# Squares, their sum, clamp and power ahead of the products on three engines

## The chip, the cores and the metric

The kernel runs on one core of one Trainium2 chip. Its metric is the device time of one execution in microseconds (us). The core's engines work through queues of their own, each in its order, and meet at semaphores: TensorE (PE in the profile, its weight loads PEld) for matrix products, VectorE (DVE), ScalarE (ACT), GpSimd (POOL) and SyncE (SP), which only issues transfers here.

## The reference

The input is x of 8 batches x 512 positions x 128 channels in float32. First comes a causal attention with 16 heads of 8 channels, a residual and a layer norm. Then follow six layers, each a windowed attention and a gated feed-forward part, both added to the stream, and a last layer norm. The part that this change touches is how each of the six layers prepares its queries and keys:

```python
qkv = x @ Wqkv                                  # x: shifted stream; 16 heads of 64
q = l2norm(q) * qs                              # t / max(norm(t), 1e-12)
k = l2norm(k) * ksc
q = q * cos * scale + rotate_half(q) * sin * scale
k = k * cos * inv + rotate_half(k) * sin * inv
out = local_attention(q, k, v)                  # blocks of 32, this one and the one before
```

Each head of 64 numbers is thus divided by its own length, multiplied by a scale, and rotated by a cosine and a sine that depend on the position.

## The kernel before

The program has three stages: the first attention, the layer loop, and the last layer norm. The change lies in the layer loop. It has 6 layers x 8 batches x 8 units = 384 steps, written out one after another for each engine. A unit is a block of 128 positions (`j`, four of them) and one half of the heads (`hf`, 8 of 16). The function `step(n)` exists once per engine and lists what this engine does in step n, and this hand-written order is the order of its queue. It is pipelined over steps: in step n an engine works on the projection and rotation of unit n, on the scores of unit n-1, on the weighted sums of n-2 and on the turned result of n-3. Between these, at numbered spots, `ff(n, spot)` places a share of the feed-forward part and of the output projection of one or two batches earlier, so that one batch's feed-forward part spreads over 11 steps.

For unit n, queries and keys of 8 heads (128 positions x 1024 numbers) go this way; names are those of the profile's rows:

- TensorE projects them into two banks of PSUM (L1067, `proj_done`).
- ScalarE copies them to `raw` (L524) and writes their squares to `sq` (L527). Ahead of both, in most steps, it computes the exponentials `pr` of unit n-2 (L511), which need VectorE's `sm`. raw may be overwritten once the sine and cosine products of unit n-1 have read it, sq once its sum has been taken.
- GpSimd multiplies raw by a table of signed sines into `qs_` (L394, "the sine product"). VectorE multiplies raw by a table of cosines into `qc` (L747, "the cosine product"). `raw`, `sq`, `qc` and `qs_` are quarters of one tile, so the rows show all of them as heads_qk.
- VectorE sums the squares of each head into the 16 columns of `ss` (L754, "red"), GpSimd clamps them from below into `cl` (L402) and raises them to the power -1/2 into `rn` (L405).
- VectorE adds the swapped halves of `qs_` to `qc` (L762, "the add") and multiplies by `rn` into `qkr` (L789, "the normalization").
- In step n+1 TensorE turns qkr, ScalarE copies it, and TensorE computes the scores; in step n+1 VectorE takes their maxima `mx` (L770) and subtracts them into `sm` (L774); in step n+2 it sums the exponentials (`lsum`, L730), takes the reciprocal (`rl`, L733) and scales the weighted sum into `on` (L782).

VectorE's order in a step is: feed-forward at spot 0; lsum and reciprocal of unit n-2; the cosine product and red of unit n; feed-forward at spot 1; the add of unit n; feed-forward at spot 2; mx and sm of unit n-1; on of unit n-2; the normalization of unit n. In the last of every 8 steps (`late`) lsum and reciprocal stand behind red. GpSimd's order is: in one step of 8 the power of the feed-forward norm (`frs`, L387); the sine product; the clamp; the power; and once a layer the next layer's table.

Spots that matter here: at spot 0 stand the additions to the stream (L815, L816, L847, L849), the normed input `fxn` (L837) and one gated product (L798); at spot 1 stand `fd` (L822) and the diagonal `fdg` (L831); at spot 2 two more gated products.

Of the kernel before, what the change touches and what calls it, by code (L numbers as in the profile page):

```python
# [23 lines left out]
ALU = mybir.AluOpType  # L24
ACT = mybir.ActivationFunctionType
AX = mybir.AxisListType
# [88 lines left out]
def need(eng, sem, value):  # L115

    if isinstance(value, int) and value <= 0:
        return
    eng.wait_ge(sem, value)  # L119


def build(nc, x, wq1_d, wk1_d, wv1_d, wqkv_d, qs_d, ks_d, wo_d, lng_d, lnb_d, w1_d, b1_d, w2_d, b2_d,
          rot_d, masks_d, ident_d, parts_d, out):
    with ExitStack() as ctx:
        def sb(name, shape, dt=F32):
            return ctx.enter_context(nc.sbuf_tensor(name, shape, dt))

        def sem(name):
# [12 lines left out]
        neghalf = sb("neghalf", [P, H])  # L141
# [39 lines left out]
        sq, raw, qc, qs_ = (heads_qk[:, i * 2 * HH * D:(i + 1) * 2 * HH * D].rearrange("p (h d) -> p h d", d=D)  # L181
                              for i in range(4))
        kz = heads_qk[:].bitcast(F16).rearrange("p (g r t) -> p g r t", g=G1, r=GH)
        ss = sb("ss", [P, 2 * HH])
        cl = sb("cl", [P, 2 * HH])
        rn = sb("rn", [P, 2 * HH])
# [25 lines left out]
        QK, VB, KB, SB_, F1, OB, FB = banks[:, 0:2, :], banks[:, 2, :], banks[:, 3, :], banks[:, 4, :], \  # L212
# [21 lines left out]
        proj_done, v_done, raw_done, sq_done, v_copied = sem("proj_done"), sem("v_done"), sem("raw_done"), sem("sq_done"), sem("v_copied")  # L234
        vwin_in = (sem("vwin_in_even"), sem("vwin_in_odd"))
        red_done, clamp_done, rn_done, cos_done, sin_done, add_done, norm_done, tab_done = (
            sem("red_done"), sem("clamp_done"), sem("rn_done"), sem("cos_done"), sem("sin_done"), sem("add_done"), sem("norm_done"),
            sem("tab_done"))
# [118 lines left out]
        def _(pool):  # L357
# [23 lines left out]
            def step(n):  # L381
                l, b, it, u, hf, j = unit_of(n)
                for f, v in feeds(n):
                    if v == 5:
                        pool.wait_ge(fv_done, f + 1)
                        need(pool, dg_done, f)
                        pool.tensor_tensor(frs[:], fv[:], neghalf[:, 0:NT], ALU.pow).then_inc(frs_done, 1)  # L387
                if n >= N:
                    return

                pool.wait_ge(raw_done, n + 1)
                pool.wait_ge(tab_done, l + 1)
                need(pool, add_done, n)
                pool.tensor_tensor(qs_.rearrange("p (a h) d -> p a h d", a=2),  # L394
                                   raw.rearrange("p (a h) d -> p a h d", a=2),
                                   tab[:, l % 2, 2 * j + 1, :].rearrange("p (a o d) -> p a o d", a=2, o=1)
                                   .broadcast_to([P, 2, HH, D]),
                                   ALU.mult).then_inc(sin_done, 1)

                pool.wait_ge(red_done, n + 1)  # L400
                need(pool, rn_done, n)
                pool.tensor_scalar(cl[:], ss[:], 1e-24, None, ALU.max).then_inc(clamp_done, 1)  # L402
                pool.wait_ge(clamp_done, n + 1)
                need(pool, norm_done, n)
                pool.tensor_tensor(rn[:], cl[:], neghalf[:], ALU.pow).then_inc(rn_done, 1)  # L405
                if l + 1 < DEPTH and b == 1 and u == 6:
                    make_table(l + 1)

# [9 lines left out]
            for n in range(N + LAG):  # L418
                step(n)
# [6 lines left out]
        def _(act):  # L426
# [86 lines left out]
            def step(n):  # L513
# [5 lines left out]
                if n < N:  # L519

                    act.wait_ge(proj_done, n + 1)
                    need(act, sin_done, n)
                    need(act, cos_done, n)
                    nc.scalar.activation(raw.rearrange("p h d -> p (h d)"), QK.rearrange("p a n -> p (a n)"),  # L524
                                         ACT.Copy).then_inc(raw_done, 1)
                    need(act, red_done, n)
                    nc.scalar.activation(sq.rearrange("p h d -> p (h d)"), QK.rearrange("p a n -> p (a n)"),  # L527
                                         ACT.Square).then_inc(sq_done, 1)
                if 0 <= m3 < N:

                    it3, hf3, j3 = m3 // UNITS, m3 % UNITS // NT, m3 % NT
# [70 lines left out]
        def _(dve):  # L602
# [132 lines left out]
            def step(n):  # L735
# [5 lines left out]
                    sums(m2)  # L741
                if n < N:

                    dve.wait_ge(raw_done, n + 1)
                    dve.wait_ge(tab_done, l + 1)
                    need(dve, norm_done, n)
                    nc.vector.tensor_tensor(qc.rearrange("p (a h) d -> p a h d", a=2),  # L747
                                            raw.rearrange("p (a h) d -> p a h d", a=2),
                                            tab[:, l % 2, 2 * j, :].rearrange("p (a o d) -> p a o d", a=2, o=1)
                                            .broadcast_to([P, 2, HH, D]),  # L750
                                            ALU.mult).then_inc(cos_done, 1)
                    dve.wait_ge(sq_done, n + 1)
                    need(dve, clamp_done, n)
                    nc.vector.tensor_reduce(ss[:], sq, AX.X, ALU.add).then_inc(red_done, 1)  # L754
                if 0 <= m2 < N and late:
                    sums(m2)
                ff(n, 1)
# [509 lines left out]
```

## Time and profile before

| | us |
|---|---|
| median of 3 runs | 4609.78 (4605.73 to 4610.02) |
| the profiled execution, its own time | 4613.13 |
| its span in the profile | 4611.3 |
| VectorE busy | 3919.5 (85%) |
| ScalarE busy | 2961.0 (64%) |
| GpSimd busy | 2696.8 (58%) |
| TensorE busy, matrix products | 4105.2 (89%) |

The table gives sums over the whole span, so stages with different limits are mixed in it. The first attention takes some 590 us, the layer loop nearly all the rest. A row of the timeline gives the start of an instruction from the span's start, its length, and in brackets how long its engine had stood idle before it and what ended this. An instruction can be long because it works or because it is held up; the rows do not tell which, and one compares it with others of its kind.

### The profile page before, as it was taken

What the parts mean: (1) busy time and instruction counts of PE and PEld (TensorE: products, weight loads), DVE (VectorE), ACT (ScalarE), POOL (GpSimd) and SP (SyncE); (2) the same over time, 40 slices, a digit from 0 to 9 for tenths busy, and PEclk for the clock granted to TensorE, in tenths of its full rate; (3) what the DMA queues carried; (4) which work ended last, traced back from release to release, by engine and by line L of the source; (5) the groups of instructions that cost most, each with busy time, mean ns of one, the idle gap of its engine ahead of it and who ended that gap; (6) DMA issues with size and microseconds to landing.
All of it is one profiled execution on the core that took longest, in us unless ns stands there. A gap on an engine that the chain in (4) does not pass through costs nothing.

```text
span 4611.3 us, 108243 instructions
## 1 busy us (share of the span) xinstructions
PE 4105.2 (89%) x41611; PEld 2445.9 (53%) x41611; DVE 3919.5 (85%) x4816; ACT 2961.0 (64%) x4794; POOL 2696.8 (58%) x1239
## 2 busy tenths in 40 slices
PE   7888869999999999999999998999989999999995
PEld 3444445555555555555555555555555555555553
DVE  5566578999989888899898989989899898988985
ACT  4444456766667666676666667667676676766663
POOL 1000066666666666666666666676666666666662
PEclk9899989999999999999999999999999999999997
DMA  2000012222222222222222222222222222222221
GB/s 58 5 2 5 1 40 48 51 51 48 62 61 49 49 49 51 67 53 53 50 48 55 61 56 49 48 50 64 58 49 53 48 48 66 57 50 48 48 50 34
DMA packets 107722, 218.74 MB, mean 47 GB/s; under 512 B 34550, under 2 KB 51572, under 8 KB 107252
## 3 DMA queue, kind: packets, MB, share of 16 engines
q1 hardware_dynamic: 107252, 212.27, 19.8%
q8 instruction: 319, 5.23, 0.5%
q14 instruction: 151, 1.24, 0.1%
HBM read 21.33 MB, written 2.10 MB: 5 GB/s over the span
## 4 chain that ended last, share of the span: by engine, by line
POOL 52%; issue 47%; POOLq 1%; DVE 0%; PE 0%; ACT 0%; DVEq 0%; ACTq 0%
POOL heads_qk L394 23%; POOL rn L405 21%; POOL cl L402 7%; POOL frs L387 1%; POOLq L119 1%; PE banks L1067 0%; POOL stream L358 0%; POOL kT L359 0%; DVE y L675 0%; POOL tab L378 0%; DVE heads_qk L747 0%; POOL qv L365 0%; POOL oT L366 0%; POOL rs L422 0%; POOL rs L371 0%
## 5 line engine op out<-in xcount | busy, mean ns | idle before, releaser
L394 POOL TENSOR_TENSOR heads_qk<-heads_qk,tab 128x1024 f32<-128x1024 f32 x384 | 1103.3, 2873 | 341.6 <-ACT heads_qk L524 333.6
L405 POOL TENSOR_TENSOR rn<-cl,neghalf 128x16 f32<-128x16 f32 x384 | 1164.6, 3033 | 32.0
L747 DVE TENSOR_TENSOR heads_qk<-heads_qk,tab 128x1024 f32<-128x1024 f32 x384 | 801.3, 2087 | 42.0 <-ACT heads_qk L524 34.4
L402 POOL TENSOR_SCALAR cl<-ss 128x16 f32<-128x16 f32 x384 | 335.5, 874 | 793.9 <-DVE ss L754 793.9
L789 DVE TENSOR_TENSOR qkr<-heads_qk,rn 128x1024 f32<-128x1024 f32 x384 | 488.9, 1273 | 305.1 <-POOL rn L405 305.1
L1067 PE MATMUL banks<-wqkv,stream 128*128 128x512 f32 x1536 | 739.9, 604 | 1.7 <-ACT stream L465 1.3
L546 ACT ACTIVATE kT<-banks 64x512 f32<-64x512 f32 x768 | 454.7, 592 | 378.9 <-PE banks L889 369.4
L511 ACT ACTIVATE pr<-sm 128x512 f32<-128x512 f32 x384 | 241.8, 630 | 644.3 <-DVE sm L774 643.7
L524 ACT ACTIVATE heads_qk<-banks 128x1024 f32<-128x1024 f32 x384 | 393.7, 1025 | 220.9 <-PE banks L1067 213.4
L1120 PE MATMUL banks<-kT,qT 128*32 128x128 f32 x12288 | 418.0, 276 | 101.7 <-ACT qT L549 82.4
L889 PEld LDWEIGHTS banks<-ident,qkr 128*128 128x128 f32 x3072 | 371.9, 146 | 251.0 <-issue 174.3
L1120 PEld LDWEIGHTS banks<-kT,qT 128*32 128x32 f32 x12288 | 325.6, 110 | 330.2 <-ACT kT L546 325.9
L762 DVE TENSOR_TENSOR heads_qk<-heads_qk 128x1024 f32<-128x1024 f32 x384 | 463.9, 1208 | 2.4 <-POOL heads_qk L394 2.4
L754 DVE TENSOR_REDUCE ss<-heads_qk 128x16 f32<-128x1024 f32 x384 | 463.9, 1208 | 0.0
L562 ACT ACTIVATE p_vwin<-banks 64x512 f32<-64x512 f32 x768 | 451.7, 588 | 9.6
L889 PE MATMUL banks<-ident,qkr 128*128 128x128 f32 x3072 | 430.9, 283 | 29.6 <-DVE qkr L789 25.1
L1067 PEld LDWEIGHTS banks<-wqkv,stream 128*128 128x128 f32 x1536 | 280.7, 190 | 319.8 <-issue 318.0
L1147 PE MATMUL banks<-oT,wo 128*128 128x512 f32 x768 | 421.3, 631 | 1.7 <-DVE fh L798 1.1
L1083 PE MATMUL banks<-wqkv,stream 128*64 128x256 f32 x3072 | 417.0, 392 | 0.0
L1132 PE MATMUL banks<-qv,pT 128*32 128x128 f32 x6144 | 413.9, 273 | 0.0
L1132 PE MATMUL banks<-p_vwin,pT 128*32 128x128 f32 x6144 | 403.4, 273 | 0.0
L527 ACT ACTIVATE heads_qk<-banks 128x1024 f32<-128x1024 f32 x384 | 390.8, 1018 | 0.0
(135 smaller groups left out, 7144.2 us busy)
## 6 DMA issues: line engine op xcount, KB each, us to landing
qv<-p_vwin SPq DMA_DIRECT2D x1344, 128.0 KB, 2.4
qv<-p_vwin SPq DMA_DIRECT2D x192, 64.0 KB, 2.0
wqkv<-in_L_ffn_Wqkv_dram SPq DMA_DIRECT2D x12, 768.0 KB, 5.1
wo<-in_L_ffn_Wo_dram SPq DMA_DIRECT2D x6, 512.0 KB, 4.1
xin<-in_L_attn_x_dram SPq DMA_DIRECT2D x8, 256.0 KB, 2.8
w<-in_L_ffn_W_dram SPq DMA_DIRECT2D x6, 341.0 KB, 3.3
out_dram<-y SPq DMA_DIRECT2D x4, 256.0 KB, 2.3
out_dram<-xin SPq DMA_DIRECT2D x4, 256.0 KB, 2.3
```

The costliest lines, as they stand in the source:

```text
L394: pool.tensor_tensor(qs_.rearrange("p (a h) d -> p a h d", a=2), raw.rearrange("p (a h) d -> p a h d", a=2), tab[:, l % 2, 2 * j + 1, :].r ...
L402: pool.tensor_scalar(cl[:], ss[:], 1e-24, None, ALU.max).then_inc(clamp_done, 1)
L405: pool.tensor_tensor(rn[:], cl[:], neghalf[:], ALU.pow).then_inc(rn_done, 1)
L546: nc.scalar.activation(kT[rows, :, r, PAD + mj * P:PAD + (mj + 1) * P], KB[rows, :].rearrange("p (h t) -> p h t", t=P), ACT.Copy).then_inc ...
L747: nc.vector.tensor_tensor(qc.rearrange("p (a h) d -> p a h d", a=2), raw.rearrange("p (a h) d -> p a h d", a=2), tab[:, l % 2, 2 * j, :].r ...
L754: nc.vector.tensor_reduce(ss[:], sq, AX.X, ALU.add).then_inc(red_done, 1)
L762: nc.vector.tensor_tensor(qc.rearrange("p h (t f) -> p h t f", t=2), qc.rearrange("p h (t f) -> p h t f", t=2), qs_.rearrange("p h (t f) - ...
L789: nc.vector.tensor_tensor(qkr[:], qc, rn[:].unsqueeze(2).broadcast_to([P, 2 * HH, D]), ALU.mult).then_inc(norm_done, 1)
L889: return nc.tensor.transpose(dst, src, ident[:])
L1067: last = nc.tensor.matmul(QK[:, i, :], stream[:, batch(b, at, P)], wqkv[:, i * INNER + hf * 512:i * INNER + hf * 512 + 512], start=True, s ...
L1120: last = nc.tensor.matmul(SB_[32 * w:32 * w + 32, h * P:(h + 1) * P].rearrange("p (r k) -> p r k", r=2), qT[:, h, 32 * w:32 * w + 32], kT[ ...
L1132: last = nc.tensor.matmul(OB[32 * w:32 * w + 32, h * P:(h + 1) * P], pT[:, h, 32 * w:32 * w + 32], v[:, (2 * (m2 % NT) + w // 2) * HP + h] ...
```

## The change

Three queues are put in another order; the instructions, their operands and their semaphores stay the same. On ScalarE the squares come ahead of the raw copy. On VectorE red comes ahead of the cosine product. On GpSimd clamp and power come ahead of the sine product. With them move the waits that each of these has on the others.

```diff
@@ -388,6 +388,12 @@
                 if n >= N:
                     return
 
+                pool.wait_ge(red_done, n + 1)
+                need(pool, rn_done, n)
+                pool.tensor_scalar(cl[:], ss[:], 1e-24, None, ALU.max).then_inc(clamp_done, 1)
+                pool.wait_ge(clamp_done, n + 1)
+                need(pool, norm_done, n)
+                pool.tensor_tensor(rn[:], cl[:], neghalf[:], ALU.pow).then_inc(rn_done, 1)
                 pool.wait_ge(raw_done, n + 1)
                 pool.wait_ge(tab_done, l + 1)
                 need(pool, add_done, n)
@@ -397,12 +403,6 @@
                                    .broadcast_to([P, 2, HH, D]),
                                    ALU.mult).then_inc(sin_done, 1)
 
-                pool.wait_ge(red_done, n + 1)
-                need(pool, rn_done, n)
-                pool.tensor_scalar(cl[:], ss[:], 1e-24, None, ALU.max).then_inc(clamp_done, 1)
-                pool.wait_ge(clamp_done, n + 1)
-                need(pool, norm_done, n)
-                pool.tensor_tensor(rn[:], cl[:], neghalf[:], ALU.pow).then_inc(rn_done, 1)
                 if l + 1 < DEPTH and b == 1 and u == 6:
                     make_table(l + 1)
 
@@ -519,13 +519,13 @@
                 if n < N:
 
                     act.wait_ge(proj_done, n + 1)
+                    need(act, red_done, n)
+                    nc.scalar.activation(sq.rearrange("p h d -> p (h d)"), QK.rearrange("p a n -> p (a n)"),
+                                         ACT.Square).then_inc(sq_done, 1)
                     need(act, sin_done, n)
                     need(act, cos_done, n)
                     nc.scalar.activation(raw.rearrange("p h d -> p (h d)"), QK.rearrange("p a n -> p (a n)"),
                                          ACT.Copy).then_inc(raw_done, 1)
-                    need(act, red_done, n)
-                    nc.scalar.activation(sq.rearrange("p h d -> p (h d)"), QK.rearrange("p a n -> p (a n)"),
-                                         ACT.Square).then_inc(sq_done, 1)
                 if 0 <= m3 < N:
 
                     it3, hf3, j3 = m3 // UNITS, m3 % UNITS // NT, m3 % NT
@@ -741,6 +741,9 @@
                     sums(m2)
                 if n < N:
 
+                    dve.wait_ge(sq_done, n + 1)
+                    need(dve, clamp_done, n)
+                    nc.vector.tensor_reduce(ss[:], sq, AX.X, ALU.add).then_inc(red_done, 1)
                     dve.wait_ge(raw_done, n + 1)
                     dve.wait_ge(tab_done, l + 1)
                     need(dve, norm_done, n)
@@ -749,9 +752,6 @@
                                             tab[:, l % 2, 2 * j, :].rearrange("p (a o d) -> p a o d", a=2, o=1)
                                             .broadcast_to([P, 2, HH, D]),
                                             ALU.mult).then_inc(cos_done, 1)
-                    dve.wait_ge(sq_done, n + 1)
-                    need(dve, clamp_done, n)
-                    nc.vector.tensor_reduce(ss[:], sq, AX.X, ALU.add).then_inc(red_done, 1)
                 if 0 <= m2 < N and late:
                     sums(m2)
                 ff(n, 1)
```

VectorE's queue near the start of the loop, `heads_qk<-heads_qk,tab` being the cosine product, `ss` red, and the row below them the add:

```order
 L730 TENSOR_REDUCE lsum<-pr 128x8 [waits exp_done]
 L733 RECIPROCAL rl<-lsum 128x8 [waits sum_done]
-L747 TENSOR_TENSOR heads_qk<-heads_qk,tab 128x1024 [waits norm_done,tab_done,raw_done]
-L754 TENSOR_REDUCE ss<-heads_qk 128x16 [waits clamp_done,sq_done]
+L746 TENSOR_REDUCE ss<-heads_qk 128x16 [waits clamp_done,sq_done]
+L750 TENSOR_TENSOR heads_qk<-heads_qk,tab 128x1024 [waits norm_done,tab_done,raw_done]
 L762 TENSOR_TENSOR heads_qk<-heads_qk 128x1024 [waits sin_done,cos_done]
 L770 TENSOR_REDUCE mx<-banks 128x8 [waits s_done]
```

The cosine product now stands between red and the add; the add and all behind it keep their places.

GpSimd's queue at the loop's first two steps before the change, `heads_qk<-heads_qk,tab` being the sine product:

```order
L416 MEMSET qv 128x512 [waits v_zeroed]
L394 TENSOR_TENSOR heads_qk<-heads_qk,tab 128x1024 [waits tab_done,raw_done,v_zeroed]
L402 ISA
L402 TENSOR_SCALAR cl<-ss 128x16 [waits red_done]
L405 TENSOR_TENSOR rn<-cl,neghalf 128x16 [waits clamp_done]
L394 TENSOR_TENSOR heads_qk<-heads_qk,tab 128x1024 [waits add_done,tab_done,raw_done]
```

In this order the sine product opens the step and the power closes it.

The same place after the change:

```order
L416 MEMSET qv 128x512 [waits v_zeroed]
L393 ISA
L393 TENSOR_SCALAR cl<-ss 128x16 [waits red_done,v_zeroed]
L396 TENSOR_TENSOR rn<-cl,neghalf 128x16 [waits clamp_done]
L400 TENSOR_TENSOR heads_qk<-heads_qk,tab 128x1024 [waits tab_done,raw_done]
L393 TENSOR_SCALAR cl<-ss 128x16 [waits rn_done,red_done]
```

Now the clamp opens the step, and the sine product closes it, one queue place behind the power.

## Rows read from the trace of the kernel before

**Rows 1.** The line of ScalarE's raw copy: count, shortest/median/longest ns, first and last start.
```profile
L524 ACT ACTIVATE heads_qk<-banks x384: 1024/1025/1031, 594.8 to 4515.1; 128x1024 f32<-128x1024 f32 x192
```

**Rows 2.** The loop: length, busy us of PE, PEld, DVE, ACT, POOL; clock, DMA.
```profile
600.00:4515.00 3915.00, 3579.80 (x37696) 2180.14 (x37697) 3516.13 (x3973) 2660.83 (x4096) 2651.54 (x1200) 0.99 0.23 53
```

**Rows 3.** Who waited for whom: total us, times, longest us.
```profile
POOL cl L402 <- DVE ss L754: 793.9, 335, 4.3
...
DVE qkr L789 <- POOL rn L405: 305.1, 290, 3.2
```

**Rows 4.** VectorE in one step, in order: start us, length us, line, instruction, idle before.
```profile
2018.68 0.67 DVE L730 TENSOR_REDUCE lsum<-pr 128x8 f32<-128x512 f32 x1
2019.39 0.20 DVE L733 RECIPROCAL rl<-lsum 128x8 f32<-128x8 f32 x1
2019.86 2.12 DVE L747 TENSOR_TENSOR heads_qk<-heads_qk,tab 128x1024 f32<-128x1024 f32 x1 [0.27 <-issue]
2021.91 1.20 DVE L754 TENSOR_REDUCE ss<-heads_qk 128x16 f32<-128x1024 f32 x1
2023.04 1.21 DVE L762 TENSOR_TENSOR heads_qk<-heads_qk 128x1024 f32<-128x1024 f32 x1
2024.17 0.67 DVE L770 TENSOR_REDUCE mx<-banks 128x8 f32<-128x512 f32 x1
2024.88 0.69 DVE L774 TENSOR_TENSOR sm<-banks,mx 128x512 f32<-128x512 f32 x1
2025.49 0.68 DVE L782 TENSOR_TENSOR on<-banks,rl 128x512 f32<-128x512 f32 x1
2027.41 1.23 DVE L789 TENSOR_TENSOR qkr<-heads_qk,rn 128x1024 f32<-128x1024 f32 x1 [1.24 <-POOL rn L405]
```

**Rows 5.** GpSimd in the same step, in order.
```profile
2018.55 2.36 POOL L394 TENSOR_TENSOR heads_qk<-heads_qk,tab 128x1024 f32<-128x1024 f32 x1 [1.31 <-ACT heads_qk L524]
2023.21 1.16 POOL L402 TENSOR_SCALAR cl<-ss 128x16 f32<-128x16 f32 x1 [2.31 <-DVE ss L754]
2024.45 2.93 POOL L405 TENSOR_TENSOR rn<-cl,neghalf 128x16 f32<-128x16 f32 x1
```

**Rows 6.** The cosine product's group on the page: busy us, mean ns, idle before.
```profile
L747 DVE TENSOR_TENSOR heads_qk<-heads_qk,tab 128x1024 f32<-128x1024 f32 x384 | 801.3, 2087 | 42.0 <-ACT heads_qk L524 34.4
```

**Rows 7.** GpSimd and VectorE where a feed-forward instruction precedes the add.
```profile
2033.26 0.25 POOL L402 TENSOR_SCALAR cl<-ss 128x16 f32<-128x16 f32 x1 [2.42 <-DVE ss L754]
2033.60 2.93 POOL L405 TENSOR_TENSOR rn<-cl,neghalf 128x16 f32<-128x16 f32 x1
...
2033.81 1.22 DVE L762 TENSOR_TENSOR heads_qk<-heads_qk 128x1024 f32<-128x1024 f32 x1
```

**Rows 8.** The loop's stretch, VectorE's instructions on the stream alone.
```profile
600.00:4515.00 3915.00, 165.62 (x233) 0.99 0.23 53
```

**Rows 9.** Feed-forward groups of VectorE in the loop: busy us, mean ns, idle before.
```profile
L798 DVE SCALAR_TENSOR_TENSOR fh<-banks,be,fg 128x512 f32<-128x512 f32 x138 | 102.4, 742 | 0.0
...
L837 DVE SCALAR_TENSOR_TENSOR fxn<-fd,lng,banks 128x512 f32<-128x512 f32 x47 | 34.8, 741 | 0.0
...
L822 DVE TENSOR_TENSOR fd<-stream,banks 128x512 f32<-128x512 f32 x47 | 32.3, 688 | 1.5
```

**Rows 10.** ScalarE in that step, in order.
```profile
2025.61 0.63 ACT L511 ACTIVATE pr<-sm 128x512 f32<-128x512 f32 x1 [1.81 <-DVE sm L774]
2027.13 1.02 ACT L524 ACTIVATE heads_qk<-banks 128x1024 f32<-128x1024 f32 x1 [0.89 <-PE banks L1067]
2028.05 1.02 ACT L527 ACTIVATE heads_qk<-banks 128x1024 f32<-128x1024 f32 x1
```

**Rows 11.** TensorE's projection of queries and keys one step later.
```profile
2036.39 1.96 PE L1067 MATMUL banks<-wqkv,stream 128*128 128x512 f32 x4
```

**Rows 12.** Two stretches at the loop's start, columns as in rows 2.
```profile
600.00:610.00 10.00, 1.80 (x9) 1.70 (x9) 6.71 (x5) 2.16 (x4) 6.39 (x3) 0.65 0.17 39
610.00:620.00 10.00, 8.75 (x59) 4.51 (x57) 7.16 (x9) 5.86 (x9) 6.03 (x3) 0.66 0.24 54
```

## The prediction

> **What bounds the kernel now.** I read the page's totals, then the table of stretches, then who waits for whom, then the instructions of VectorE, GpSimd and ScalarE in one step of the layer loop, in order of time. The loop starts its 384 steps between 594.8 and 4515.1 us [rows 1]: 3920.3 us over 383 intervals, 10.24 us a step, and 4611.3 - 3920.3 = 691.0 us of the span outside it, which the change does not touch. In the loop TensorE is busy 3579.8 of 3915 us, VectorE 3516.1, ScalarE 2660.8, GpSimd 2651.5 [rows 2]. TensorE's figure invites the reading that it is the bound; the waits say otherwise. The two largest waits of the loop that concern the heads are GpSimd's clamp for VectorE's sums (793.9 us, 335 times) and VectorE's normalization for GpSimd's power (305.1 us, 290 times) [rows 3]. So in three steps out of four VectorE arrives first at the point where it needs GpSimd, and the period is a ring of these two engines: lsum, reciprocal, cosine product, head sums (red), on VectorE; clamp (cl) and power (rn) on GpSimd; normalization (qkr) on VectorE. [rows 4] has this ring on VectorE, [rows 5] on GpSimd. While cl and rn run, VectorE does add, mx, sm and on, and it is out of work only for the last 1.24 us before qkr.
>
> The sine product, the longest instruction of GpSimd's step (2.36 us alone), sits at the other end of that engine's step: it runs from 2018.55 to 2020.91, while VectorE does lsum, reciprocal and the cosine product. It costs the ring only what the cosine product loses beside it: 2.12 us instead of about 1.2 in [rows 4], and over the run 801.3 - 384 x 1.21 = 337 us [rows 6].
>
> **What the change does to the ring.** No instruction is added or removed; each of the 384 steps has the same ones in another order, and no DMA moves. On GpSimd the sine product is now third. It still needs only raw, but it queues behind cl and rn, and these still need red. VectorE's next instruction after red and cos (and, in 2 steps of 8, a feed-forward one) is the add, which needs the sine product. So the power, which had VectorE's add, mx, sm and on beside it, now stands ahead of the add and has only the cosine product beside it; add, mx, sm, on and qkr follow in a row after GpSimd is through. The wait for rn before qkr disappears; the wait for the sine product before the add takes its place and is several times as long. Behind the waiting add, VectorE's whole queue stands: mx, sm, on, qkr and the next step's sums and red, for which GpSimd itself waits.
>
> **The new step, term by term.** GpSimd's leg, from the end of red to the start of the add:
> - end of red (2021.91 + 1.20 = 2023.11) to the start of cl at 2023.21: 0.10 [rows 4, 5].
> - start of cl to start of rn, 2023.21 to 2024.45: 1.24 [rows 5]. That cl lasts 1.16 for 16 numbers per partition because the add began at 2023.04 and lasted to 2024.25 [rows 4], and cl could not end before it. Where the add came later, cl took 0.25 us, and rn followed 0.34 us after cl's start [rows 7]. In the new order cos follows red immediately, has the same shape and also two inputs in on-chip memory, so I take the 1.24; its other end is 0.34.
> - rn 2.93 [rows 5]. Nothing on VectorE stretches it in most steps.
> - the sine product straight after it, 2.36 [rows 5]: the value with VectorE held up or idle, and VectorE is idle then, waiting for it. An instruction of qkr's kind that overlaps its start would lengthen it by up to that instruction's 1.23; qkr now comes after it.
> - its end to the add: 0.03, as from rn's end (2024.45 + 2.93 = 2027.38) to qkr at 2027.41 [rows 4, 5].
> Sum 6.66 us.
>
> VectorE's leg, from the add to the end of the next red, start to start from [rows 4]: add to mx 1.13, mx to sm 0.71, sm to on 0.61, on 0.68 less the 0.07 by which one record overlaps the next (red ends 2023.11, add starts 2023.04) 0.61, qkr 1.23 less 0.07 is 1.16, lsum to reciprocal 0.71, reciprocal 0.20 less 0.07 is 0.13, red 1.20. Sum 6.26 us.
>
> The feed-forward instructions of VectorE ahead of red and between add and mx lie in this leg as well: those on the stream 165.6 us [rows 8] less fd's 32.3, the gated products 102.4 and fxn 34.8 [rows 9]: 270.5 us over 382 steps in that stretch, 0.71 us a step. fd and the diagonal, which stand between cos and add, fall under the wait and cost nothing there; the diagonal may hold rn back in one step of 8, by anything from nothing to the add's 1.21 us, and I take half: 0.07. In the last step of every 8 the program puts lsum and reciprocal behind cos, which are now covered: -0.84/8 = -0.10.
>
> Cosine product and its former loss beside the sine product are covered too: 1.2 us against GpSimd's 6.66. Step: 6.66 + 6.26 + 0.71 + 0.07 - 0.10 = 13.60 us, against 10.24.
>
> **Do the other engines keep up?** ScalarE: in a step it does exp, then the two copies. exp follows sm by 0.73 us (2024.88 to 2025.61) and takes 0.63 [rows 4, 10]; with the squares first they end at most 0.73 + 0.63 + 1.02 = 2.4 us after the start of sm, and raw 0.9 us later at 3.3 (2027.13 to 2028.05 from one copy's start to the next's). On VectorE on, qkr, lsum and reciprocal come to 0.61 + 0.61 + 1.16 + 0.71 + 0.13 = 3.2 us from sm to red. So the squares are ready 0.8 us early, raw about when red begins, and cos, one red later, waits for nothing. The squares' place ahead of raw is worth about 0.1 us a step at most: in the old order they would end at 3.3. raw's new wait, for the previous sine product, is satisfied before exp can start, since sm comes after the add. TensorE: from qkr's end (2028.64) to the end of the projection for the step after (2036.39 + 1.96 = 2038.35) are 9.7 us [rows 4, 11]; the squares may start about 0.25 us before the next qkr ends, at 13.3. It has 3.6 us to spare and becomes the engine that waits.
>
> Total: 383 x 13.60 = 5208.8; outside the loop 691.0; the last step is longer by 3.4 too; the profiled execution's own time lies 1.8 us above its span (4613.13), and 3.3 us above the median of the runs shown (4609.78). 5208.8 + 691.0 + 3.4 + 1.8 - 3.3 = 5902, taken as 5900 us.
>
> **Rivals.**
> - Less contention (slower, but less so): raw comes late enough that cos starts after cl has run. Then cl and rn start 0.34 apart instead of 1.24: 0.90 x 383 = 345 us less, 5555 us. For it: the 0.25 us of [rows 7], and raw ends only 1.1 us before cos can start. Against it: raw would have to be another 1.1 us late, and more for cl to go first. The Trainium skill (“SBUF — State Buffer”, “Who interferes with whom”) says of the pair of ports that the two engines share that whoever starts first holds it for the whole instruction; by that, a late cos would stay locked out through rn and little of this gain would be left, about 5900 again. The trace does not agree for rn: an add of 1.22 us ran inside rn's 2.93 and neither was longer than alone [rows 7].
> - TensorE becomes the bound. With 13.6 us a step it stands idle about 4 us in each. At the loop's start, after a stretch with 1.80 of 10 us busy, the granted clock was still 0.66 over the next 10 us, with 8.75 busy [rows 12]; that is much of the time at the lower level, 1.2 GHz. The rule of “TensorE: Matmul & The Clock Gate”, “What's actually happening”, in the Trainium skill, that the throttled state is the default and activity lifts it, fits these rows. If the whole 9.7 us chain doubled it would exceed its 13.3 us by 6.1 and the step would be 19.7; half of that is +3.05 x 383 = 1168, about 7070 us. It decides only once the chain is more than 3.6 us longer; ScalarE's copies in it do not stretch, and in the loop the clock was 0.99 with 9% idle [rows 2].
> - Faster: the add finds the sine product done, qkr finds rn done, and both old losses go. 305 us of waits and 337 of contention give 642; TensorE's idle time in the loop, 3915 - 3580 = 335 us, limits it to 4610 - 335 = 4275 us. For it: GpSimd is busy only 6.9 us of a step, and its 794 us of waiting for red looks as if an earlier red would help. It decides if VectorE has at least 6.7 us of work between red and add. It has 1.2, plus one feed-forward instruction in 2 steps of 8.
> - Partly hidden: red of the next step gets ahead some other way, between 4700 and 5500. The engines run their queues in order, and red stands behind qkr, so I see no way.
>
> **Chances.** Forecast 0.78, its own range 5720 to 6080 (0.45 us a step either way, some 3% of the step, for gaps between records I cannot see). Less contention 0.09, TensorE 0.06, partly hidden 0.03, faster 0.03, no change 0.01. The range 5550 to 6100 takes in the first and reaches to the second. A measurement of this kernel tells 0.2%, about 9 us, from no change: faster 0.03, same 0.01, slower 0.96.
>
> **What the next profile shows if this is right.** The waits of qkr for rn and of cl for red change roles: the largest wait of VectorE is its add for the sine product, 384 times at about 6.66 + 0.07 - 1.2 = 5.5 us, some 2100 us in all. The cosine product is 1.2 us throughout, the sine product 2.36, cl 1.16. GpSimd still waits for red, 13.6 - 6.7 = 6.9 us a step. The step is near 13.6 us, TensorE's busy share in the loop falls to about 70%. It is wrong if the add does not wait, if TensorE's granted clock drops and squares wait for the projection, or if cl stays at 0.25 us.

## The result

The changed kernel takes 5881.03 us (median of 4 runs, 5875.04 to 5883.11) against 4609.38 before: a ratio of 1.2759, with an interval of 1.2737 to 1.2781. It is slower by 1272 us. The forecast was 5900.

The profiled execution took 5880.3 us, its span is 5878.5. First the line of ScalarE's first copy of a step, now the squares (columns as in rows 1), then the loop's stretch (columns as in rows 2), which answers to [rows 1, 2]:

```profile
L523 ACT ACTIVATE heads_qk<-banks x384: 1023/1023/1029, 588.5 to 5778.6; 128x1024 f32<-128x1024 f32 x192
```

```profile
600.00:5780.00 5180.00, 4012.83 (x37694) 2340.96 (x37694) 3117.33 (x3969) 2671.15 (x4096) 2517.02 (x1198) 0.90 0.17 40
```

The step is (5778.6 - 588.5) / 383 = 13.55 us instead of 10.24; 688.4 us lie outside these 383 steps, against 691.0 before. So the whole loss is in the step. VectorE's busy time in the loop fell from 3516 to 3117 us, in a loop that is a third longer: it works less and waits more.

Who waited for whom in the changed kernel, against [rows 3]:

```profile
POOL cl L393 <- DVE ss L746: 2426.5, 384, 8.3
DVE heads_qk L762 <- POOL heads_qk L400: 1875.3, 384, 5.9
ACT pr L511 <- DVE sm L774: 1620.3, 337, 7.7
```

The normalization's wait for the power is gone from the list. In its place stands the add's wait for the sine product, in every one of the 384 steps. The clamp waits for red three times as long as before: two engines wait for each other in turn, and each wait is long because the other engine's leg now has almost nothing beside it.

One step without feed-forward work, VectorE in order, from one add to the next, against [rows 4]:

```profile
2029.70 1.22 DVE L762 TENSOR_TENSOR heads_qk<-heads_qk 128x1024 f32<-128x1024 f32 x1 [5.54 <-POOL heads_qk L400]
2030.95 0.69 DVE L770 TENSOR_REDUCE mx<-banks 128x8 f32<-128x512 f32 x1
2031.68 0.69 DVE L774 TENSOR_TENSOR sm<-banks,mx 128x512 f32<-128x512 f32 x1
2032.29 0.68 DVE L782 TENSOR_TENSOR on<-banks,rl 128x512 f32<-128x512 f32 x1
2032.89 1.22 DVE L789 TENSOR_TENSOR qkr<-heads_qk,rn 128x1024 f32<-128x1024 f32 x1
2034.02 0.68 DVE L730 TENSOR_REDUCE lsum<-pr 128x8 f32<-128x512 f32 x1
2034.73 0.20 DVE L733 RECIPROCAL rl<-lsum 128x8 f32<-128x8 f32 x1
2034.85 1.18 DVE L746 TENSOR_REDUCE ss<-heads_qk 128x16 f32<-128x1024 f32 x1
2035.95 1.22 DVE L750 TENSOR_TENSOR heads_qk<-heads_qk,tab 128x1024 f32<-128x1024 f32 x1
2042.73 1.23 DVE L762 TENSOR_TENSOR heads_qk<-heads_qk 128x1024 f32<-128x1024 f32 x1 [5.57 <-POOL heads_qk L400]
```

GpSimd in the same step, against [rows 5]:

```profile
2036.12 1.15 POOL L393 TENSOR_SCALAR cl<-ss 128x16 f32<-128x16 f32 x1 [6.52 <-DVE ss L746]
2037.36 2.93 POOL L396 TENSOR_TENSOR rn<-cl,neghalf 128x16 f32<-128x16 f32 x1
2040.25 2.37 POOL L400 TENSOR_TENSOR heads_qk<-heads_qk,tab 128x1024 f32<-128x1024 f32 x1
```

From 2036.03, the end of red, to 2042.73, the add, VectorE has 1.22 us of work. GpSimd's three instructions stand one behind the other in these 6.70 us. From the add to the end of the next red are 6.33 us, in which GpSimd has nothing to do.

### The profile page after: what moved, and what is told of

The parts are those of the page before. It is cut to its first block, busy times and chain, and to the rows that moved or that the text cites. A ratio compares the mean times of both kernels' runs of the same rounds, so it can differ in the third digit from the quotient of the medians.

```text
span 5878.5 us, 108628 instructions
## 1 busy us (share of the span) xinstructions
PE 4529.7 (77%) x41611; PEld 2601.0 (44%) x41611; DVE 3521.0 (60%) x4816; ACT 2970.5 (51%) x4794; POOL 2565.8 (44%) x1239
## 4 chain that ended last, share of the span: by engine, by line
issue 71%; POOL 28%; POOLq 0%; DVE 0%; PE 0%; ACT 0%; DVEq 0%; ACTq 0%
POOL rn L396 17%; POOL cl L393 8%; POOL heads_qk L400 2%; POOL frs L387 1%; POOLq L119 0%; POOL tab L378 0%; PE banks L1067 0%; POOL stream L358 0%; POOL kT L359 0%; DVE y L675 0%; POOL qv L365 0%; POOL oT L366 0%; POOL rs L422 0%; POOL rs L371 0%; DVE ss L746 0%
## 5 line engine op out<-in xcount | busy, mean ns | idle before, releaser
L762 DVE TENSOR_TENSOR heads_qk<-heads_qk 128x1024 f32<-128x1024 f32 x384 | 480.8, 1252 | 1875.3 <-POOL heads_qk L400 1875.3
L393 POOL TENSOR_SCALAR cl<-ss 128x16 f32<-128x16 f32 x384 | 442.8, 1153 | 2426.5 <-DVE ss L746 2426.5
L889 PE MATMUL banks<-ident,on 128*128 128x128 f32 x1536 | 315.9, 341 | 966.1 <-DVE on L782 965.7
L400 POOL TENSOR_TENSOR heads_qk<-heads_qk,tab 128x1024 f32<-128x1024 f32 x384 | 902.7, 2351 | 0.0
L889 PEld LDWEIGHTS banks<-ident,on 128*128 128x128 f32 x1536 | 204.7, 167 | 1271.9 <-DVE on L782 1258.9
L1083 PE MATMUL banks<-wqkv,stream 128*64 128x256 f32 x3072 | 590.8, 522 | 0.0
L889 PEld LDWEIGHTS banks<-ident,qkr 128*128 128x128 f32 x3072 | 417.7, 159 | 282.0 <-issue 270.7
L889 PE MATMUL banks<-ident,qkr 128*128 128x128 f32 x3072 | 459.3, 299 | 10.2 <-DVE qkr L789 9.3
L750 DVE TENSOR_TENSOR heads_qk<-heads_qk,tab 128x1024 f32<-128x1024 f32 x384 | 466.8, 1216 | 0.0
L1147 PE MATMUL banks<-oT,wo 128*128 128x512 f32 x768 | 454.5, 677 | 2.4 <-DVE fh L798 1.1
L523 ACT ACTIVATE heads_qk<-banks 128x1024 f32<-128x1024 f32 x384 | 393.0, 1023 | 48.1 <-PE banks L1067 40.9
```

The lines of the kernel that those rows point to most:

```text
L762: nc.vector.tensor_tensor(qc.rearrange("p h (t f) -> p h t f", t=2), qc.rearrange("p h (t f) -> p h t f", t=2), qs_.rearrange("p h (t f) - ...
L889: return nc.tensor.transpose(dst, src, ident[:])
L1083: last = nc.tensor.matmul(VB[64 * r:64 * r + 64, c * HP * D:(c + 1) * HP * D].rearrange("p (h d) -> p h d", d=D), stream[:, batch(b, at + ...
L1147: last = nc.tensor.matmul(FB, wo[:, c, :], oT[:, c, :], start=(c == 0), stop=(c == 7))
```

## Experiments

All were timed in rounds with the kernel before on the same chip (4601 to 4606 us there). Each line number below is the kernel's own.

### One part of the change at a time

**GpSimd's part alone.** Only the diff's first block, the sine product behind the power:

```diff
+                pool.tensor_scalar(cl[:], ss[:], 1e-24, None, ALU.max).then_inc(clamp_done, 1)
...
+                pool.tensor_tensor(rn[:], cl[:], neghalf[:], ALU.pow).then_inc(rn_done, 1)
                 pool.wait_ge(raw_done, n + 1)
```

> Only GpSimd's queue is changed (clamp, power, sine product); VectorE keeps cosine product ahead of red, ScalarE raw ahead of the squares. Theory (the sine product behind the power stands ahead of the add, and that is the whole loss): the leg from red to the add is still on GpSimd alone. The cosine product, which was hidden in it, is now ahead of red and on the path, +1.14 us a step; no VectorE instruction with two inputs in SBUF holds the clamp any more, -0.90. So the step of 13.55 becomes about 13.8 and the time 5970 us (5900 to 6050); clamp near 0.25 us, VectorE waits before the add in every step. Rival (the loss comes from the orders not fitting each other, or from the later raw copy): near 4610, at most 5000.

Measured: 5991.7 us (ratio 1.3012, 1.2990 to 1.3034), 1.9% above the whole change. The clamp's group in 3700 us of the loop (line and instruction, count | busy us, mean ns | idle us before it and what ended that), and VectorE's longest wait in the whole run (total us, times, longest us):

```profile
L393 POOL TENSOR_SCALAR cl<-ss 128x16 f32<-128x16 f32 x267 | 79.0, 296 | 2013.3 <-DVE ss L754 2013.3
```

```profile
DVE heads_qk L762 <- POOL heads_qk L400: 1965.9, 384, 6.1
```

The step is 13.85 us. The clamp is short (0.296 us on average), since red, not the cosine product, is VectorE's last instruction ahead of the wait; and the cosine product has moved onto the path. Both terms came as expected, and GpSimd's part by itself carries the whole loss and a little more.

**VectorE's and ScalarE's parts**, GpSimd as before (the diff's last two blocks).

> VectorE's and ScalarE's parts of the change, GpSimd's queue as before (sine product, clamp, power). Theory: the sine product is off the ring again and the cosine product too, since red starts ahead of it; the ring norm, sums, red, clamp, power, norm is about 8.1 us with the feed-forward, VectorE's own work about 8.2 us a step, and TensorE's 9.4 us a step (3580 us of 3915) become the bound: 4280 to 4500 us, taken as 4380. Rival (red's place is worth nothing because the sine product holds GpSimd until the clamp anyway): 4550 to 4650. Rival (the later raw delays the sine product and with it the add): 4650 to 4900.

Measured: 4503.56 us (0.9778, 0.9762 to 0.9795). It is 124 us above the value taken and 3.6 us above the range. The direction is that of the theory; the size was missed. The second rival (the later raw delays the sine product) has a share in it, though not by way of the add: without ScalarE's part, in the next run, the time is 83 us less. The sine product ends 1.13 us after red in the median step, and in 290 of 384 steps it is still running when the cosine product starts and holds that up, so that the cosine product takes 2.301 us on average, 1.1 us more than by itself:

```profile
L750 DVE TENSOR_TENSOR heads_qk<-heads_qk,tab 128x1024 f32<-128x1024 f32 x384 | 883.6, 2301 | 0.0
```

**VectorE's part alone:**

```diff
+                    dve.wait_ge(sq_done, n + 1)
+                    need(dve, clamp_done, n)
+                    nc.vector.tensor_reduce(ss[:], sq, AX.X, ALU.add).then_inc(red_done, 1)
                     dve.wait_ge(raw_done, n + 1)
```

> VectorE's part alone: red ahead of the cosine product, with raw ahead of the squares on ScalarE and the sine product first on GpSimd as before. Theory: as with ScalarE's part, but raw and with it the sine product come 0.92 us earlier, so that the clamp finds GpSimd free sooner; red needs the squares, which end 0.1 us after VectorE could start it. 4280 to 4450 us, taken as 4350, and not above the run with ScalarE's part. Rival (ScalarE's order is what lets red come early; without it red waits for the squares 0.9 us a step): 4600 to 4700.

Measured: 4420.17 us (0.9599, 0.9583 to 0.9615), 4.0% faster than before: in the range, 70 us above the value taken, and the fastest kernel here that computes the whole result. So one of this change's three parts is an improvement. With red first, the cosine product no longer stands ahead of red, and GpSimd's clamp gets its input sooner. The groups of the cosine product and of the clamp on the page of this kernel:

```profile
L750 DVE TENSOR_TENSOR heads_qk<-heads_qk,tab 128x1024 f32<-128x1024 f32 x384 | 534.7, 1392 | 0.0
...
L402 POOL TENSOR_SCALAR cl<-ss 128x16 f32<-128x16 f32 x384 | 463.7, 1208 | 33.4 <-DVE ss L746 33.3
```

The clamp's wait for red falls from 793.9 us [rows 3] to 33.3, and the cosine product from 2.087 us [rows 6] to 1.392. How much of the gain is the earlier red and how much the lesser contention, no run here separates. One step, GpSimd and then VectorE's two products in it:

```profile
2004.72 2.37 POOL L394 TENSOR_TENSOR heads_qk<-heads_qk,tab 128x1024 f32<-128x1024 f32 x1 [2.20 <-ACT heads_qk L524]
2007.58 1.15 POOL L402 TENSOR_SCALAR cl<-ss 128x16 f32<-128x16 f32 x1 [0.49 <-DVE ss L746]
2008.82 3.86 POOL L405 TENSOR_TENSOR rn<-cl,neghalf 128x16 f32<-128x16 f32 x1
```

```profile
2007.41 1.22 DVE L750 TENSOR_TENSOR heads_qk<-heads_qk,tab 128x1024 f32<-128x1024 f32 x1
2008.66 1.23 DVE L762 TENSOR_TENSOR heads_qk<-heads_qk 128x1024 f32<-128x1024 f32 x1
```

In this step two feed-forward instructions stand ahead of red, and the sine product is over (2007.09) before VectorE's cosine product begins. That is so in 94 of the 384 steps. In the other 290 the sine product is still running when red ends (by 0.27 us in the median); there the clamp waits for the sine product ahead of it in GpSimd's queue and not for red, and the cosine product is still held for a moment. The add finds the sine product done in all of them. What stays is that clamp and power are held, the one by the cosine product, the other, in 243 steps, by the add: 3.86 us instead of 2.93.

**ScalarE's part alone**, squares ahead of raw (the diff's second block).

> ScalarE's part alone: squares ahead of raw, VectorE and GpSimd as before. Theory: raw comes 0.92 us later, and both products wait for it. Cosine and sine product then start together and shut each other out, one of them for the length of the other; as the cosine product stands ahead of red, up to 1 us a step is lost: 4650 to 4950 us, taken as 4750. Rival (raw has that much time in hand, squares early do no harm): 4590 to 4630.

Measured: 4652.65 us (1.0094, 1.0077 to 1.0111). It costs 47 us, the low end of the range and well below the value taken: raw later by one copy does do harm, but about 0.12 us a step and not up to 1. In this order the cosine product waits for raw in some steps, and in others starts first and holds the sine product, for which the add then waits 90.6 us in the first 3700:

```profile
L762 DVE TENSOR_TENSOR heads_qk<-heads_qk 128x1024 f32<-128x1024 f32 x357 | 432.4, 1211 | 90.6 <-POOL heads_qk L394 90.6
```

### What the terms of the step are worth

**Nothing with two inputs behind red.** In the changed kernel lsum and reciprocal are put between red and the cosine product:

```diff
-                if 0 <= m2 < N and not late:
-                    sums(m2)
                 if n < N:
...
                     nc.vector.tensor_reduce(ss[:], sq, AX.X, ALU.add).then_inc(red_done, 1)
+                if 0 <= m2 < N and not late:
+                    sums(m2)
+                if n < N:
                     dve.wait_ge(raw_done, n + 1)
```

> The changed kernel with lsum and reciprocal moved between red and the cosine product on VectorE (in the last step of 8 they stay behind it). Neither has two inputs in SBUF, so the clamp runs right after red and the cosine product starts only when the power is under way. Theory: the 0.90 us of the clamp was the cosine product holding it, and goes; lsum and reciprocal, 0.84 us in 7 steps of 8, pass under the wait as well. 13.55 - 0.90 - 0.73 = 11.9 us a step, 5260 us (5200 to 5350), clamp 0.25. Rival 1 (the clamp's 1.15 us is its own length): only the 0.73 goes, 5600. Rival 2 (the power holds the ports for its whole length, as a rule of the notes says): the cosine product is shut out until the power ends and then meets the sine product, +1.2 us: 5700.

Measured: 5317.47 us (1.1551, 1.1532 to 1.1571), in the theory's range and 57 us above its value; 0.90 x 49 = 44 us of these are 49 steps, the first two and 47 eighth ones, where nothing stands between red and the cosine product and the clamp stays at 1.15 us (the theory had counted all as freed). GpSimd and VectorE in one step:

```profile
2007.29 0.25 POOL L393 TENSOR_SCALAR cl<-ss 128x16 f32<-128x16 f32 x1 [6.26 <-DVE ss L744]
2007.63 2.93 POOL L396 TENSOR_TENSOR rn<-cl,neghalf 128x16 f32<-128x16 f32 x1
2010.52 2.37 POOL L400 TENSOR_TENSOR heads_qk<-heads_qk,tab 128x1024 f32<-128x1024 f32 x1
```

```profile
2005.99 1.21 DVE L744 TENSOR_REDUCE ss<-heads_qk 128x16 f32<-128x1024 f32 x1
2007.12 0.68 DVE L730 TENSOR_REDUCE lsum<-pr 128x8 f32<-128x512 f32 x1
2008.29 1.22 DVE L752 TENSOR_TENSOR heads_qk<-heads_qk,tab 128x1024 f32<-128x1024 f32 x1 [0.26 <-issue]
```

The clamp takes 0.25 us when a reduction runs beside it, and the cosine product runs inside the power at its usual 1.22, in 335 steps. So 0.90 us of the clamp's 1.15 in the changed kernel was the cosine product's hold, and the power does not hold the cosine product in turn.

**The sine product between clamp and power:**

```diff
                 pool.tensor_scalar(cl[:], ss[:], 1e-24, None, ALU.max).then_inc(clamp_done, 1)
-                pool.wait_ge(clamp_done, n + 1)
-                need(pool, norm_done, n)
-                pool.tensor_tensor(rn[:], cl[:], neghalf[:], ALU.pow).then_inc(rn_done, 1)
                 pool.wait_ge(raw_done, n + 1)
...
                                    ALU.mult).then_inc(sin_done, 1)
+                pool.wait_ge(clamp_done, n + 1)
+                need(pool, norm_done, n)
+                pool.tensor_tensor(rn[:], cl[:], neghalf[:], ALU.pow).then_inc(rn_done, 1)
```

> The changed kernel with GpSimd's order clamp, sine product, power. Theory (what costs is the time from red to the end of the sine product, since the add and all of VectorE behind it wait for it): the add starts 3.8 us after red instead of 6.7; the power, which the add now holds up at its start as one instruction of two SBUF inputs, runs 2.9 to 3.9 us beside add, mx, sm, on, and the normalization comes 6.9 to 7.6 us after red instead of 9.8: 2.2 to 2.9 us a step less, 4770 to 5050, taken as 5040. Rival (GpSimd's chain from red through all three instructions is what counts, in any order): 5880.

Measured: 4762.34 us (1.0343, 1.0325 to 1.0360), 1119 us below the changed kernel, with the same three instructions on GpSimd after the same red. That decides against the rival: it is the distance from red to the end of the sine product that costs, not GpSimd's sum. The theory had the direction and missed the size: the time is 278 us below the value taken, which was the slow end of 2.2 to 2.9 us a step, and 8 us below the range. The step is 10.66 us, 2.89 less than the changed kernel's, since the power was not held at all: 2.926 us on average. A power from GpSimd's queue and the add beside it on VectorE:

```profile
2018.54 2.93 POOL L405 TENSOR_TENSOR rn<-cl,neghalf 128x16 f32<-128x16 f32 x1
```

```profile
2018.68 1.22 DVE L762 TENSOR_TENSOR heads_qk<-heads_qk 128x1024 f32<-128x1024 f32 x1 [2.56 <-POOL heads_qk L397]
```

### Is there more in VectorE's part?

**The cosine product waits for the clamp as well** (VectorE's part alone, and one wait):

```diff
+                    dve.wait_ge(clamp_done, n + 1)
                     dve.wait_ge(raw_done, n + 1)
```

> VectorE's part alone, with the cosine product also waiting for the clamp. Theory: the clamp falls from 1.2 to 0.25 us, but the cosine product starts 0.44 us later and now meets the start of the power and holds that up instead; what the one gains the other loses, 4380 to 4480, taken as 4425 against 4420 for VectorE's part alone. Rival (the power is not held up when it starts together with the cosine product): 4300 to 4370.

Measured: 4425.12 us (0.9615, 0.9599 to 0.9631), as the theory had it (4425). The clamp is 0.25 us, and the power, which now starts 0.05 us behind the cosine product, 3.96:

```profile
2017.46 0.25 POOL L402 TENSOR_SCALAR cl<-ss 128x16 f32<-128x16 f32 x1
2017.79 3.96 POOL L405 TENSOR_TENSOR rn<-cl,neghalf 128x16 f32<-128x16 f32 x1
```

```profile
2017.74 1.22 DVE L751 TENSOR_TENSOR heads_qk<-heads_qk,tab 128x1024 f32<-128x1024 f32 x1 [0.53 <-POOL cl L402]
```

**lsum and reciprocal between red and the cosine product** (VectorE's part alone, with the edit shown above).

> VectorE's part alone, with lsum and reciprocal between red and the cosine product. Theory: the clamp and the power run unhindered (0.25 and 2.93 us instead of 1.21 and 3.55 on average), but red has nothing in front of it any more while it waits for the squares; TensorE, busy 94% with VectorE's part alone, allows little more: 4330 to 4450, taken as 4380. Rival (waiting for the squares costs all of the 0.84 us): 4550 to 4700.

Measured: 4425.84 us (0.9614, 0.9598 to 0.9630), in the range, 46 us above the value taken. Clamp and power are now nearly free (0.376 and 3.040 us on average), red waits 478 us for the squares where it waited 235 in VectorE's part alone, and the time is the same. Three kernels with GpSimd's leg at three lengths thus stand within 6 us. A shorter leg on GpSimd no longer changes the time.

**Is it TensorE?** Two kernels leave out chunks 1, 2, 4 and 5 of the eight whose sum is the output projection, so that TensorE has four products less per batch and layer. Both expectations put these products at 0.25 us of TensorE a step, 95 us in all. That is too little: by the pages TensorE's busy time fell by 148.8 us in the first kernel and by 145.5 in the second:

```diff
             def out(f, c):
+                if c in (1, 2, 4, 5):
+                    return
                 last = nc.tensor.matmul(FB, wo[:, c, :], oT[:, c, :], start=(c == 0), stop=(c == 7))
```

First the changed kernel so cut.

> The changed kernel without four of the eight matrix products of each output projection (chunks 1, 2, 4 and 5 are left out of the sum), about 0.25 us of TensorE a step. Theory (the ring of VectorE and GpSimd sets the step and TensorE waits for it): 5880, within 15 us. Rival (TensorE, at its lower granted clock of 0.90, takes part in setting the step): 5790 or below.

Measured: 5871.62 us (5870.08 to 5880.54), 9 us below the changed kernel, as the theory had it and no more than a measurement can tell. The add waits 1869.5 us for the sine product, against 1875.3. TensorE's saving went into its own waits; the largest, 1258.9 us in the changed kernel, is now:

```profile
PEld banks L889 <- DVE on L782: 1404.8, 368, 7.6
```

Then VectorE's part alone so cut.

> VectorE's part alone, without the same four of eight products of each output projection. Theory (with the ring shortened TensorE's own queue is the bound, which is why shortening GpSimd's part further gave nothing): 0.25 us x 383 = 95 us less than 4420, so 4325 (4290 to 4370). Rival (something else than TensorE holds it at 4420): 4400 to 4430.

Measured: 4345.16 us (4344.47 to 4352.3), in the theory's range and 75 us less than with all products, about half of the 145.5 us of work that TensorE was spared. The same cut that gave the changed kernel 9 us thus gives this one 75: TensorE's queue has a part in setting the time of VectorE's part alone, and none to speak of in the changed kernel. That it is the only bound there is not shown; with fewer products the waits of the ring grow again (the clamp's for red from 33.3 to 76.8 us).

## Why the prediction held, and where it did not

**The ring.** The reading that VectorE and GpSimd wait for each other in turn, and that the power changes from covered to bare, is shown by the two timelines above, and by the runs that take the change apart: GpSimd's part alone costs 1386 us, the two others alone gain 185 and cost 47. One reading of the list of waits was loose: the clamp's and the normalization's waits are not the two largest that concern the heads, since ScalarE's for sm (643.7 us) and GpSimd's for raw (333.6) stand above the second. They are the largest in the loop between VectorE and GpSimd, and that is what the argument needs.

**The leg on GpSimd.** Forecast and measured, in us: red to clamp 0.10 and 0.09; clamp to power 1.24 and 1.24; power to sine product 2.93 and 2.89; sine product 2.36 and 2.37; to the add 0.03 and 0.11. Sum 6.66 and 6.70. Between the two ends that were given for the clamp, the upper was right, and for the reason given: the clamp takes 1.15 us in all 384 steps here, and 0.25 where lsum stands behind red. The three groups on the page of the changed kernel:

```profile
L393 POOL TENSOR_SCALAR cl<-ss 128x16 f32<-128x16 f32 x384 | 442.8, 1153 | 2426.5 <-DVE ss L746 2426.5
...
L400 POOL TENSOR_TENSOR heads_qk<-heads_qk,tab 128x1024 f32<-128x1024 f32 x384 | 902.7, 2351 | 0.0
...
L750 DVE TENSOR_TENSOR heads_qk<-heads_qk,tab 128x1024 f32<-128x1024 f32 x384 | 466.8, 1216 | 0.0
```

The cosine product is 1.216 us on average where it was 2.087 [rows 6]: 334 us of contention went, as the prediction had it, and bought nothing, since the product runs under the wait.

**The leg on VectorE.** 6.26 forecast, 6.33 in the step shown. Averaged over all steps, with feed-forward work and the eighth step, GpSimd's leg is 6.71 us and VectorE's 6.85, where the forecast's terms give 6.73 and 6.87. So the sum came out close in both of its parts, and not because one made up for the other. The average step is 13.55 against 13.60 forecast; the difference of 0.05 is 19 us over the loop, which is the miss of the whole. One sub-term was too large: the power is 2.962 us on average, so the diagonal costs it about 0.03 us a step and not 0.07.

**ScalarE.** The squares follow the exponentials and raw follows them, 0.66 and 0.92 us apart, as forecast:

```profile
2004.93 0.63 ACT L511 ACTIVATE pr<-sm 128x512 f32<-128x512 f32 x1 [6.70 <-DVE sm L774]
2005.59 1.02 ACT L523 ACTIVATE heads_qk<-banks 128x1024 f32<-128x1024 f32 x1
2006.51 1.02 ACT L527 ACTIVATE heads_qk<-banks 128x1024 f32<-128x1024 f32 x1
```

In this step red starts at 2007.38, 0.77 us after the squares' end where 0.8 was forecast, and waits for neither. ScalarE is idle for 6.70 us ahead of the exponentials: it follows the ring.

**What missed.** The add's total wait was forecast at some 2100 us and is 1875. The step's average was right, but not where the wait is booked: in the eighth step VectorE comes to lsum first and waits there for the exponentials, 158 us in the loop, and only then at the add; and fd and the diagonal shorten the add's wait by their length, which the figure of 5.5 a step had left out. TensorE's busy share was forecast at about 70% and is 4013 of 5180 us, 77%: some of its products take longer, those of the output projection 677 ns instead of 631 on average, and the granted clock of the loop is 0.90 instead of 0.99. The prediction had the clock fall in a rival and not in the forecast. It also named a falling clock together with squares that wait for the projection as a sign of being wrong. Both came, and neither reached the step, as the next paragraph shows.

**The rival on TensorE.** In the changed kernel TensorE stands idle for 3 us of a step on average, and in the step below for 4.03 us before it gets VectorE's on. Five stretches of 2 us (columns as in rows 2, PEclk behind the five engines):

```profile
2002.00:2004.00 2.00, 0.00 (x0) 0.00 (x0) 2.00 (x3) 0.00 (x0) 0.00 (x0) 1.00 0.02 4
2004.00:2006.00 2.00, 0.45 (x4) 0.42 (x4) 1.97 (x4) 1.04 (x2) 0.00 (x0) 1.00 0.00 0
2006.00:2008.00 2.00, 2.00 (x11) 0.75 (x9) 1.97 (x4) 2.00 (x3) 0.00 (x0) 0.57 0.00 0
2008.00:2010.00 2.00, 2.00 (x4) 0.96 (x4) 1.69 (x2) 0.01 (x1) 1.27 (x2) 0.57 0.00 0
2010.00:2012.00 2.00, 2.00 (x15) 1.52 (x14) 0.00 (x0) 0.72 (x2) 2.00 (x1) 1.00 0.00 0
```

After the idle stretch the granted clock is 0.57 for 4 us of full work, that is mostly the lower level of 1.2 GHz, and then whole again. Over the loop it is 0.90. The trace thus agrees with the rule that the Trainium skill gives in “TensorE: Matmul & The Clock Gate”, “What's actually happening”, that an idle array is throttled and work lifts it. The rival's condition was more than 3.6 us in the chain, and one such episode costs less, by estimate 1.7 us, 0.43 of the 4 us. The squares waited for the projection 40 times, 40.9 us in all, but VectorE's sums waited for the squares only once, for 7.0 us, and the run with fewer products shows that TensorE does not set the step.

```profile
L746 DVE TENSOR_REDUCE ss<-heads_qk 128x16 f32<-128x1024 f32 x384 | 454.8, 1184 | 7.5 <-ACT heads_qk L523 7.0
```

**The rival with less contention** is answered by the run with lsum behind red. There the cosine product did come after the clamp, and the 0.9 us were gained, in the seven steps of eight where this held. The Trainium skill's rule in “SBUF — State Buffer”, “Who interferes with whom”, that whoever starts first has the shared pair of ports for the whole instruction, would have cost an estimated 1.2 us there instead. For clamp, cosine product and sine product the traces agree with it; for the power they do not (see the last section).

**The rival that ends faster** failed for the reason given, that VectorE has 1.2 us of work between red and the add. But its other half was worth more than the prediction gave it: red ahead of the cosine product gains 185 us where the sine product stays in front. The prediction did not take the change's three parts apart, and so did not see that one of them is a gain.

## What to carry to other kernels

Where two engines form a ring, ask of every instruction not how long it is but what runs beside it, and move it only to where something still does: here a power of 2.9 us that had VectorE's work beside it became bare, and the step grew by 3.3 us. A change of several moves is best priced move by move, since one of them may be the good one. And when the ring gets shorter, look for the next bound: here, 4% on, a still shorter leg on GpSimd gained nothing, and TensorE's queue had a part in the time.

## What the runs showed of the hardware

GpSimd's power of 16 numbers per partition was held by a VectorE instruction with two inputs in on-chip memory only if that instruction started first. Started 0.14 us ahead of the add it took 2.93 us (2.92 to 2.94 in all 384 steps with the sine product between clamp and power). Started 0.16 us behind the add's start it took 3.86 (243 steps of VectorE's part alone), and 0.05 us behind the cosine product's 3.96 (all 384 steps of the run in which that product waits for the clamp). VectorE's instruction took 1.22 or 1.23 us in the three steps shown, though the power was under way for all of its time in the first. In the other two the power grew by 0.93 and 1.03 us, when 1.07 and 1.17 us of VectorE's instruction were left at its start: some 0.14 us less both times. So the power seems to need the shared way into the memory once, some 0.14 us after its start, and to leave it free after that; the runs show the durations, the reason is inferred. The sine product, 1024 numbers per partition, holds a cosine product that starts behind it until its own end: in [rows 4, 5] the cosine product ends 1.07 us after the sine product and takes 2.12 us instead of 1.22.
